# Reordering the second layer's stages around the vector work, and carrying each row's gate through the scatter

## The chip, the cores and the metric

One core of one Trainium2 chip runs the whole program. The metric is the device time of one execution in microseconds (us). The core has five engines with a queue each: PE (matmul; its weight loads are shown as PEld), DVE (vector), ACT (activation), POOL (GpSimd) and SP (which here only starts DMAs). They run side by side and wait for one another on semaphores.

## The reference, cut to what matters

Four blocks follow each other on 4 x 1024 tokens of 128 features. Each adds its result to its input `x`, and each but the first step normalises its input first.

```
x += attention(layernorm(x))          # layer 0: 16 heads, softmax, gates
x += recurrent(layernorm(x))          # layer 0: 4 steps over the batch, then h = tanh(x Wo + c Uo + b)
x += linear_attention(layernorm(x))   # layer 1: 8 heads, chunks, rms-normalised heads, Wo
h  = layernorm(x)                     # layer 1: mixture of experts, 8 experts, top 2
g  = sigmoid(h @ Wg)
out = x + sum over the two best experts e: g[e] * (gelu(h @ W1[e] + b1[e]) @ W2[e] + b2[e])
```

The change touches the end of the recurrent block (`h`), the linear attention and the experts, that is the kernel's last 40% or so.

## The kernel before, in words

The first part (up to about 680 us) computes the softmax attention and the recurrence, and is left alone but for one value of the padding rows. The second part runs on four *units*. A unit is two batches and one half of their tokens: `UNITS = ((0, 0), (2, 0), (0, 1), (2, 1))`, 8 tiles of 128 tokens, in two halves (`.0` and `.1`). The jobs of a unit, in the order of their dependence:

- `h` (PE, 2 x 2 matmuls, tanh on ACT) and `hT` (transpose back, DVE adds it to `x`);
- `ln2`: layernorm on DVE (L1379 takes the statistics, then a chain of some 20 short operations of 8 columns; L1398 applies it to half 0, ACT to half 1);
- `x2T` (transposes), `qf0 qf1 kf0 kf1 v kt0 kt1` (projections, exp on ACT, key transposes), `S` (states, L1742), `A..` (scores, L1758; DVE masks them in L1496, 4 masks of 128x512 for two jobs), `O0 O1` (L1774 and L1783), `on0 on1` (transposes, copied and squared on ACT);
- `rms`: the heads' norm on DVE (L1500 to L1504), `onT`, `wo1` (DVE adds it to `x`, L1508);
- `ln3`: the second layernorm on DVE, into the rows `xrow`; `x3T`, `gate` (exp on ACT), `top2` (DVE, L1520 to L1536: ranks of the experts by pairwise comparison, the two gate values into `gate2`), `pos` (PE sums give every token its place in its expert's list; DVE makes indices of it, L1539 to L1543);
- `rows`: POOL scatters the unit's tokens, twice each, into the DRAM array `xrows`, sorted by expert: 16 indirect DMAs of 128 rows (L1327). A row has 128 features and 4 more columns, of which one holds the row's home, its place in the result.

Behind that the experts work on 39 *tiles* of 256 rows. `list_tiles` (DVE) writes, in three goes, which rows and which expert a tile has: tiles 0 to 8 may run once units 0 and 1 are scattered, 9 to 16 after unit 2, 17 to 38 after unit 3. SP loads a tile's rows (`xg`, 4 buffers). PE transposes them (`turn`), does the up projection (L1693, 8 matmuls) and, one tile later, the down projection (L1678, 16 matmuls). DVE first copies the expert's weights to a fixed place, in `fetch_weights`, which stands in DVE's queue where the tile stands in the order: up weights `w1s`, `b1s`; then the eviction of the result of two tiles before into `ysb` (L1438, bias added; 4 buffers); then down weights `w2s`, `b2s`. POOL works out the homes (`find_homes`, three operations of 2 columns; rows of the padding get a place of their own behind the results) and scatters the results to `yrows` with two indirect DMAs a tile (L1347). SP may load tile `i` into its buffer once `find_homes(i - 4)` has read it.

At the end SP waits for all scatters, loads the two results of every token back from `yrows` (8 DMAs of 512 KB), DVE multiplies each by its gate and adds it (L1556, 64 operations of 128x128), and SP stores the four batches.

`unit_order()` writes the one list `ORDER` by hand. Every engine goes through it and does its share of every job, so the list sets the order on each engine. For unit n and the one before it, o:

```
h(n)  rms(o)  hT(n)  onT(o)  ln2(n)  wo1(o)  x2T(n) and the rest of the front, half 0   ln3(o)
S A00 A01 (n, half 0)   front(n, half 1)   x3T gate (o)   A10 A11 O0 O1 (n, half 0)  S(n, half 1)   top2(o)
A00 A01 (n, half 1)   on0 on1   pos(o)   A10 A11 O0 O1 on0 on1 (n, half 1)   rows(o)
```

In the last unit, tile 0 stands behind `top2` and tile 1 behind `pos`; tiles 2 to 10 stand between the last unit's `rms`, `onT`, `wo1`, `ln3`, `x3T`, `gate`, `top2`, `pos` and its four quarters of `rows`.

## Time and profile before

| | us |
|---|---|
| median of the 3 timed runs | 1161.47 (1161.29 to 1162.0) |
| the profiled execution's own time | 1158.79 |
| its span from first to last instruction | 1156.9 |

| engine | busy us | share of the span |
|---|---|---|
| PE | 961.1 | 83% |
| ACT | 681.1 | 59% |
| DVE | 509.5 | 44% |
| PEld | 508.7 | 44% |
| POOL | 199.0 | 17% |

Shares over the whole span mix the long softmax stage, which the change leaves alone, with the units, the tiles and the end. They say little about the change; the stretches of the rows further down do. The time between the span and the profiled execution's own time (1.9 us) lies around the program.

### The profile page before, as it was taken

Reading aid. Unit: us, or ns where it says so; the run is one execution under the profiler, and the core shown is the slowest. Engines: PE = TensorE matmul, PEld = TensorE weight load, DVE = VectorE, ACT = ScalarE, POOL = GpSimd, SP = SyncE. Lnnn points to the kernel's source line nnn. Section 1 sums busy time; section 2 is a strip of 40 time slices with the busy share of each in tenths; the row PEclk is TensorE's granted clock in tenths of the full one; section 3 lists DMA queues with packets and bytes.
Section 4 is the critical chain, followed back from the end, with each engine's and each line's share of the span. In section 5 each row is a group of like instructions: output and inputs, shape, how many; then the busy total and the mean of one; then the engine's idle time right before and its main releaser. Section 6 shows DMA issues by size and latency. Waiting matters only on the chain. (4 is left out here: it accounts for less than half of the span.)

```text
span 1156.9 us, 19761 instructions
## 1 busy us (share of the span) xinstructions
PE 961.1 (83%) x6558; PEld 508.7 (44%) x6558; DVE 509.5 (44%) x1737; ACT 681.1 (59%) x923; POOL 199.0 (17%) x307
## 2 busy tenths in 40 slices
PE   3289999999999999999999859796978686789970
PEld 2123232333333333333323427574766575689860
DVE  5705243462543534622030452737466455424325
ACT  1078989888888888888888414342524234345530
POOL 2000000000000000000000020005041173777770
PEclk9579999999999999999999889998979798989995
DMA  5300402313023023137000040001001021122216
GB/s 147 138 27 26 158 12 90 104 57 121 18 82 111 0 95 98 54 115 220 1 29 1 1 161 4 1 1 39 1 29 29 10 62 33 53 72 68 70 53 222
DMA packets 55723, 75.61 MB, mean 65 GB/s; under 512 B 6264, under 2 KB 41848, under 8 KB 55384
## 3 DMA queue, kind: packets, MB, share of 16 engines
q1 hardware_dynamic: 50144, 63.23, 17.1%
q0 software_dynamic: 4544, 9.45, 2.3%
q10 hardware_dynamic: 960, 1.97, 0.5%
q8 instruction: 44, 0.72, 0.3%
q14 instruction: 31, 0.25, 0.1%
HBM read 30.97 MB, written 43.58 MB: 64 GB/s over the span
## 5 line engine op out<-in xcount | busy, mean ns | idle before, releaser
L925 ACT ACTIVATE prob<-ps 128x1024 f32<-128x1024 f32 x512 | 494.1, 1023 | 124.9 <-PE ps L1069 119.7
L1083 PE MATMUL ps<-prob,V_st 128*32 128x512 f32 x2048 | 280.1, 620 | 0.1
L1069 PE MATMUL ps<-Q_st,K_st 32*128 32x512 f32 x1024 | 204.4, 506 | 37.4 <-ACT prob L925 22.5
L1069 PEld LDWEIGHTS ps<-Q_st,K_st 32*128 32x128 f32 x1024 | 78.9, 185 | 189.6 <-ACT prob L925 149.7
L580 POOL COPY V_st<-VG 128x256 f32<-128x256 f32 (+1 forms) x16 | 6.7, 421 | 569.5 <-PE ps L1083 552.4
L1693 PE MATMUL ps<-xgT,w1s 128*128 128x256 f32 x312 | 83.8, 417 | 25.0 <-issue 23.0
L1347 POOL DMA_INDIRECT yrows<-ysb,home_int x78 | 81.0, 1039 | 47.6 <-DVE ysb L1438 17.9
L1585 ACT ACTIVATE XX<-ps,b1s 128x256 f32<-128x256 f32 x156 | 63.4, 470 | 42.5 <-PE ps L1693 38.8
L1327 POOL DMA_INDIRECT xrows<-xrow,idx x64 | 63.7, 996 | 111.9 <-DVE idx L1543 94.3
L1678 PEld LDWEIGHTS ps<-w2s,XX 128*128 128x128 f32 x624 | 77.7, 196 | 2.5
L1693 PEld LDWEIGHTS ps<-xgT,w1s 128*128 128x128 f32 x312 | 61.9, 209 | 35.0 <-issue 25.0
L1678 PE MATMUL ps<-w2s,XX 128*128 128x128 f32 x624 | 77.2, 278 | 0.0
L1083 PEld LDWEIGHTS ps<-prob,V_st 128*32 128x32 f32 x2048 | 40.7, 109 | 65.2 <-issue 63.4
L814 DVE COPY OT<-ps 128x512 f32<-128x512 f32 x32 | 22.0, 688 | 90.0 <-PE ps L1083 89.8
L1496 DVE TENSOR_TENSOR Am<-ps,const_sb 128x512 f32<-128x512 f32 x64 | 39.8, 684 | 39.0 <-PE ps L1758 38.4
L666 DVE TENSOR_TENSOR qk<-ps,bqkvg 128x256 f32<-128x256 f32 x28 | 11.9, 424 | 78.4 <-PE ps L982 73.0
L1438 DVE TENSOR_TENSOR ysb<-ps,b2s 128x256 f32<-128x256 f32 x39 | 16.5, 423 | 65.2 <-PE ps L1678 65.2
L1573 ACT ACTIVATE xgT<-ps 128x256 f32<-128x256 f32 x39 | 14.8, 382 | 50.9 <-PE ps L1668 50.8
L1569 ACT ACTIVATE oT<-ps 128x512 f32<-128x512 f32 x16 | 9.6, 597 | 58.8 <-PE ps L1783 58.8
L824 DVE RECIPROCAL rden<-ps 128x16 f32<-128x16 f32 x32 | 8.1, 253 | 73.2 <-PE ps L1137 73.2
L1569 ACT ACTIVATE QK<-ps,fb 128x512 f32<-128x512 f32 x32 | 22.0, 687 | 25.9 <-PE ps L1723 25.9
L1758 PE MATMUL ps<-QK 32*128 32x128 f32 x512 | 31.8, 306 | 3.6 <-DVE Am L1496 3.6
(298 smaller groups left out, 1200.9 us busy)
## 6 DMA issues: line engine op xcount, KB each, us to landing
xrows<-pad SPq DMA_DIRECT2D x8, 2376.0 KB, 9.5
qk_rows<-split SPq DMA_DIRECT2D x14, 512.0 KB, 3.4
Q_st<-qk_rows SPq DMA_DIRECT2D x64, 96.0 KB
K_st<-qk_rows SPq DMA_DIRECT2D x60, 96.0 KB
xg<-xrows SPq DMA_DIRECT2D x39, 132.0 KB, 2.2
w<-in_w SPq DMA_DIRECT2D x2, 2048.0 KB, 9.8
qk_rows<-split SPq DMA_DIRECT2D x14, 256.0 KB, 3.4
QK<-yrows SPq DMA_DIRECT2D x4, 512.0 KB, 4.9
```

The lines of the kernel that those rows point to most:

```text
L814: v.tensor_copy(OT[:, qh], O[:, qh]).then_inc(o_copied, 1)
L925: act.activation(prob[:, n % PROBS], S[:, n % 2], ACT.Exp).then_inc(probs_ready, 1)
L1069: mm = pe.matmul(S[:, n % 2, j], K_st[rows, i, kt * P:(kt + 1) * P], Q_st[rows, i, qh * HN:(qh + 1) * HN], start=True, stop=True)
L1083: mm = pe.matmul(O[VW * j:VW * (j + 1), qh], V_st[:, i, kt, j], prob[:, (2 * slot + j // 2) % PROBS, j % 2], start=(kt == 0), stop=(kt == ...
L1327: pool.indirect_dma_start(xrows[:], bass.IndirectOffsetOnAxis(ap=idx[:, k, a * HT + t:a * HT + t + 1], axis=0), xrow[:, k, a, t], None).th ...
L1347: pool.indirect_dma_start(yrows[:], bass.IndirectOffsetOnAxis(ap=home_int[:, s, t:t + 1], axis=0), ysb[:, s, t], None).then_inc(y_placed[s ...
L1496: v.tensor_tensor(Am[:, cp, 2 * jp + j].rearrange("p c g q -> p (c g) q"), ps[:, k].rearrange("p (m q) -> p m q", q=P), causal.unsqueeze(1 ...
L1569: act.activation(to, ps[:, k], func, **more).then_inc(free[k], 1)
L1585: ins = act.activation(hid(i, f), ps[:, k, (f % 2) * MT:(f % 2 + 1) * MT], ACT.Gelu_apprx_tanh, bias=b1s[:, i % 2, f:f + 1])
L1678: mm = pe.matmul(ps[:, k, t * D:(t + 1) * D], hid(i, f)[:, t * P:(t + 1) * P], w2s[:, i % 2, f], start=(f == 0), stop=(f == FT - 1))
L1693: mm = pe.matmul(ps[:, k, (f % 2) * MT:(f % 2 + 1) * MT], w1s[:, i % 2, f * P:(f + 1) * P], xgT[:, i % 2], start=True, stop=True)
L1758: mm = pe.matmul(ps[:, ks[j], at_col:at_col + P], Kf[rows, a, g, cols], Qf[rows, a, g, cols], start=True, stop=True)
```

## The change

What it does, part by part:

- **Order of the units.** `h` of the next unit goes ahead of the last part of the current one, `hT` between its `O0.1` and `O1.1`, so `ln2(n)` is the first job of unit n. `rms(o)`, `onT(o)`, `wo1(o)`, `ln3(o)`, `x3T`, `gate` and `top2` of the unit before follow, further apart from one another. `rms`, `ln3` and `top2` are split in two jobs each (`rms2`, `ln3n`, `top2n`).
- **Weights.** `fetch_weights` becomes `fetch_up` and `fetch_down`, jobs of their own in the list, some of them ahead of the vector work that stood before a tile.
- **Rows.** All four quarters of `rows` stand together behind `pos`, in the last unit too; the second list of tiles stands right behind them.
- **Homes and gates.** The home is written as an integer, the two gates of a token go into column D + 1 of its two rows and travel with the scatter. `find_homes` is gone; DVE copies home and gate of a tile into one of 8 slots (`keep_home`, two copies of 2 columns). `output` multiplies the result with the gate: a second DVE operation of 128x256. SP waits for `keep_home(i - 4)` on DVE.
- **Padding.** A padding row's home lies beyond the array, and the scatter has a bounds check that leaves such rows out.
- **End.** Two additions of 128x1024 for every batch stand in the place of 16 multiply-and-adds.

```diff
 UT = 2 * HT
+NOWHERE = 1 << 20
+HOMES = 2 * XG
...
+    def fetch(*numbers):
+        for i in numbers:
+            order.extend((("fetch_up", i, None), ("fetch_down", i, None)))
+
+    put(0, "h.0", "h.1", "hT.0", "hT.1")
     for n in range(len(UNITS)):
         o, last = n - 1, n == len(UNITS) - 1
-        put(n, "h.0", "h.1")
-        put(o, "rms")
-        put(n, "hT.0", "hT.1")
-        put(o, "onT.0", "onT.1")
-        put(n, "ln2")
+        put(n, "ln2", "x2T.0", "x2T.1", *per_half(0, *FRONT1[1:]))
+        put(o, "rms", "rms2", "onT.0", "onT.1")
+        put(n, "S.0", "A00.0", "A01.0")
+        put(n, *per_half(1, *FRONT1[1:]))
         put(o, "wo1.0", "wo1.1")
-        put(n, "x2T.0", "x2T.1", *per_half(0, *FRONT1[1:]))
-        put(o, "ln3")
+        put(n, "A10.0", "A11.0")
+        put(o, "ln3", "ln3n")
         if last:
             order.append(("list", 0, None))
-        put(n, "S.0", "A00.0", "A01.0")
-        put(n, *per_half(1, *FRONT1[1:]))
+            fetch(0)
+        put(n, "O0.0", "O1.0", "S.1", "A00.1", "A01.1")
         put(o, "x3T.0", "x3T.1", "gate")
-        put(n, "A10.0", "A11.0", "O0.0", "O1.0", "S.1")
-        put(o, "top2")
+        put(n, "on0.0", "on1.0")
+        put(o, "top2", "top2n")
         if last:
+            fetch(1)
             tile(0)
-        put(n, "A00.1", "A01.1", "on0.0", "on1.0")
+        put(n, "A10.1", "A11.1")
+        put(n + 1, "h.0", "h.1")
         put(o, "pos")
+        if o >= 0:
+            rows(o, 0, 1, 2, 3)
         if last:
-            rows(o, 0, 1)
-            tile(1)
-        put(n, "A10.1", "A11.1", "O0.1", "O1.1", "on0.1", "on1.1")
-        if 0 <= o and not last:
-            rows(o, 0, 1, 2, 3)
-    rows(o, 2)
-    tile(2)
-    rows(o, 3)
-    put(n, "rms")
-    tile(3)
-    put(n, "onT.0", "onT.1")
-    order.append(("list", 1, None))
-    tile(4)
-    put(n, "wo1.0", "wo1.1", "ln3")
-    tile(5)
-    put(n, "x3T.0", "x3T.1")
-    tile(6)
-    put(n, "gate")
-    tile(7)
-    put(n, "top2")
-    tile(8)
-    put(n, "pos")
-    rows(n, 0, 1)
-    tile(9)
-    rows(n, 2)
-    order.append(("list", 2, None))
-    tile(10)
-    rows(n, 3)
-    tile(*range(11, NTL))
+            order.append(("list", 1, None))
+        put(n, "O0.1")
+        put(n + 1, "hT.0", "hT.1")
+        put(n, "O1.1", "on0.1", "on1.1")
+    tile(1)
+    order.append(("fetch_up", 2, None))
+    put(n, "rms")
+    order.append(("fetch_down", 2, None))
+    tile(2)
+    order.append(("fetch_up", 3, None))
+    put(n, "rms2")
+    order.append(("fetch_down", 3, None))
+    tile(3)
+    put(n, "onT.0", "onT.1")
+    fetch(4)
+    tile(4)
+    put(n, "wo1.0", "wo1.1", "ln3")
+    fetch(5)
+    tile(5)
+    put(n, "ln3n")
+    fetch(6)
+    tile(6)
+    put(n, "x3T.0", "x3T.1")
+    fetch(7)
+    tile(7)
+    put(n, "gate")
+    fetch(8)
+    put(n, "top2")
+    tile(8)
+    put(n, "top2n")
+    fetch(9)
+    put(n, "pos")
+    rows(n, 0, 1, 2, 3)
+    tile(9)
+    order.append(("list", 2, None))
+    for i in range(10, NTL):
+        fetch(i)
+        tile(i)
     return order
...
-                            sp.wait_ge(homes, 3 * (i - XG) + 2)
+                            sp.wait_ge(homes, i - XG + 1)
...
-                def find_homes(i):
...
                 def place_results(i):
                     s = i % XG
-                    pool.wait_ge(homes, 3 * i + 3)
+                    pool.wait_ge(homes, i + 1)
                     wait_free(pool, f"dn.{i}")
                     for t in range(MT // P):
-                        pool.indirect_dma_start(yrows[:], bass.IndirectOffsetOnAxis(ap=home_int[:, s, t:t + 1], axis=0),
-                                                ysb[:, s, t], None).then_inc(y_placed[s], 16)
+                        pool.indirect_dma_start(yrows[:], bass.IndirectOffsetOnAxis(ap=home_int[:, i % HOMES, t:t + 1], axis=0),
+                                                ysb[:, s, t], None, bounds_check=2 * NT * P - 1, oob_is_err=False).then_inc(y_placed[s], 16)
...
                     if i >= XG:
                         v.wait_ge(y_placed[i % XG], 32 * (i // XG))
-                    v.tensor_tensor(ysb[:, i % XG], ps[:, k, 0:MT // P * D].rearrange("p (t d) -> p t d", d=D),
-                                    b2s[:, i % 2].unsqueeze(1).to_broadcast([P, MT // P, D]), ALU.add).then_inc(free[k], 1)
-
-                def fetch_weights(i):
+                    v.wait_ge(homes, i + 1)
+                    s.did(v.tensor_tensor(ysb[:, i % XG], ps[:, k, 0:MT // P * D].rearrange("p (t d) -> p t d", d=D),
+                                          b2s[:, i % 2].unsqueeze(1).to_broadcast([P, MT // P, D]), ALU.add))
+                    v.tensor_tensor(ysb[:, i % XG], ysb[:, i % XG], gate_kept[:, i % HOMES].unsqueeze(2).to_broadcast([P, MT // P, D]), ALU.mult).then_inc(free[k], 1)
+
+                def keep_home(i):
+                    product(f"xT.{i}")
+                    if i >= HOMES:
+                        v.wait_ge(y_placed[i % XG], 32 * ((i - HOMES) // XG + 1))
+                    v.tensor_copy(gate_kept[:, i % HOMES], xg[:, i % XG, :, D + 1:D + 2].rearrange("p t o -> p (t o)"))
+                    v.tensor_copy(home_int[:, i % HOMES], xg[:, i % XG, :, D:D + 1].rearrange("p t o -> p (t o)").bitcast(I32)).then_inc(homes, 1)
+
+                def fetch_up(i):
...
+                    if i >= 1:
+                        keep_home(i - 1)
+
+                def fetch_down(i):
                     if i >= 2:
                         output(i - 2)
...
-                        s.did(v.tensor_reduce(gate2[:, :, u], placed[:], AX_X, ALU.add))
+                        s.did(v.tensor_reduce(xrow[:, :, :, :, D + 1:D + 2].rearrange("p k a t o -> p k (a t o)"), placed[:], AX_X, ALU.add))
...
+                keep_home(NTL - 1)
                 output(NTL - 2)
                 output(NTL - 1)
 
                 for b in range(B):
                     v.wait_ge(y_back[b], 32)
-                    for k in range(2):
-                        for t in range(TB):
...
+                    mine = X[:, b * TB:(b + 1) * TB]
+                    s.did(v.tensor_tensor(mine, mine, yback[b][:, 0], ALU.add))
+                    ins = v.tensor_tensor(mine, mine, yback[b][:, 1], ALU.add)
                     ins.then_inc(y_added, 1)
```

## Rows read from the trace of the kernel before

**Rows 1.** Stretches: length; busy (x) of PE, PEld, DVE, ACT, POOL; clock; DMA share, GB/s

```profile
695.13:745.73 50.60, 43.14 (x424) 32.73 (x425) 23.69 (x74) 19.14 (x38) 0.00 (x0) 0.97 0.01 1
745.73:810.14 64.41, 51.60 (x457) 39.89 (x457) 36.49 (x125) 21.84 (x45) 17.22 (x19) 0.87 0.06 18
810.14:872.63 62.49, 51.55 (x462) 39.89 (x462) 36.12 (x123) 21.86 (x45) 16.93 (x19) 0.86 0.06 18
872.63:933.54 60.91, 49.14 (x462) 38.98 (x462) 30.73 (x111) 23.72 (x50) 11.59 (x18) 0.86 0.08 22
933.54:988.96 55.42, 38.26 (x239) 33.99 (x240) 30.59 (x126) 21.05 (x48) 28.61 (x47) 0.88 0.15 46
988.96:1035.51 46.55, 37.20 (x225) 33.45 (x225) 17.14 (x73) 15.81 (x40) 35.12 (x52) 0.89 0.20 62
1035.51:1120.65 85.14, 83.99 (x568) 77.56 (x568) 31.92 (x125) 43.43 (x109) 61.75 (x110) 1.00 0.22 67
```

**Rows 2.** PE in order of time in units 1 and 2, with idle before

```profile
777.29 1.72 PE L1758 MATMUL ps<-QK 32*128 32x128 f32 x32
...
782.83 0.20 PE L1813 MATMUL ps<-selb,upto 128*128 128x64 bf16 x1 [2.79 <-DVE selb L1531]
...
785.09 3.27 PE L1758 MATMUL ps<-QK 32*128 32x128 f32 x32 [1.87 <-DVE Am L1496]
...
802.06 1.25 PE L1656 MATMUL ps<-const_sb,sq 128*128 128x128 f32 x8 [1.28 <-DVE sq L1504]
...
810.14 1.77 PE L1656 MATMUL ps<-const_sb,xn 128*128 128x128 f32 x8 [4.69 <-DVE xn L1398]
```

**Rows 3.** DVE alone: `hT`+`ln2`, `ln3`, `list` 0, `top2`, a `fetch_weights`; last PE alone: `O1.1`, `on`

```profile
738.14:745.71 7.57, 6.91 (x36) 1.00 0.00 0
873.88:880.23 6.35, 5.69 (x33) 0.87 0.01 4
880.18:884.02 3.84, 3.35 (x23) 1.00 0.00 0
904.69:910.05 5.36, 5.08 (x13) 0.65 0.10 25
960.68:962.10 1.42, 1.35 (x7) 0.50 0.00 0
...
728.08:731.64 3.56, 3.43 (x53) 1.00 0.02 5
```

**Rows 4.** PE in order of time among the tiles, with idle before

```profile
961.28 3.46 PE L1693 MATMUL ps<-xgT,w1s 128*128 128x256 f32 x8 [7.28 <-issue]
...
994.91 3.65 PE L1693 MATMUL ps<-xgT,w1s 128*128 128x256 f32 x8 [1.98 <-issue]
...
1013.48 0.69 PE L1668 MATMUL ps<-const_sb,xg 128*128 128x128 f32 x2 [5.02 <-DMA xg<-xrows]
```

**Rows 5.** Groups of instructions from 600 us on: scatter, eviction, a reduction of 1024 columns

```profile
L1347 POOL DMA_INDIRECT yrows<-ysb,home_int x78 | 81.0, 1039 | 47.6 <-DVE ysb L1438 17.9 <-POOL home_int L1340 14.9 <-issue 14.8
...
L1438 DVE TENSOR_TENSOR ysb<-ps,b2s 128x256 f32<-128x256 f32 x39 | 16.5, 423 | 65.2 <-PE ps L1678 65.2
...
L1500 DVE TENSOR_REDUCE rr<-sq 128x64 f32<-128x1024 f32 x4 | 4.9, 1220 | 22.4 <-ACT st_act L1626 22.4
```

**Rows 6.** The end in order of time

```profile
1120.69 0.42 DVE L1438 TENSOR_TENSOR ysb<-ps,b2s 128x256 f32<-128x256 f32 x1 [1.36 <-PE ps L1678]
...
1127.36 0.96 POOL L1347 DMA_INDIRECT yrows<-ysb,home_int  x1 [0.30 <-issue]
1128.63 0.96 POOL L1347 DMA_INDIRECT yrows<-ysb,home_int  x1 [0.31 <-issue]
1130.99 1.77 SPq L1289 DMA_DIRECT2D QK<-yrows  x4
...
1144.56 8.73 DVE L1556 SCALAR_TENSOR_TENSOR XX<-w,gate,XX 128x128 f32<-128x128 f32 x32
```

**Rows 7.** The stretch of the last loads, as in the first group

```profile
1132.00:1144.00 12.00, 0.00 (x0) 0.00 (x0) 8.03 (x30) 0.00 (x0) 0.00 (x0) 0.50 1.01 385
```

More of the change, by code:

```diff
@@ L197, in unit_order @@
     return order
 ORDER = unit_order()
+ALONE = ("list", "rows", "fetch_up", "fetch_down", "ln2", "ln3", "ln3n", "rms", "rms2", "top2", "top2n")
 class Banks:
@@ L356, in build @@
                 late += [(f"{job}.{u}.{a}.{j}", k) for j, k in enumerate(next(pair))]
-            elif job not in ("ln2", "ln3", "rms", "top2"):
+            else:
                 late.append((f"{job}.{u}.{a}", next(turns)))
@@ L1512, in _ @@
                         statistics(u, w8[:, 1])
+                    elif job == "ln3n":
+                        scales(w8[:, 1])
                         s.wait()
@@ L1592, in _ @@
                         continue
-                    if job in ("list", "rows"):
+                    if job in ALONE and job not in ("ln2", "ln3n"):
                         continue
```

63 lines of the change are left out of this document (25 added, 38 removed).

## Prediction

> **What bounds the kernel now.** I read the page first: slices 24 to 39 are where the change acts. Then the stretches [rows 1], cut where each unit's `x2T` starts (695.13, 745.73, 810.14, 872.63), at the up projections of tiles 2, 9 and 17 (933.54, 988.96, 1035.51) and at the last down projection. The reader is to see three regimes.
>
> In the units PE is busy 51.6 of 64.4 and of 62.5 us at a mean clock of 0.87, and DVE 36 [rows 1]: neither is full, they take turns. PE's order in time says on what [rows 2]: the next unit's `x2T` waits 4.69 us for `ln2`; `pos` waits 2.79 us for `top2`, and the scores behind it 1.87 us for masks that stand behind `top2` in DVE's queue; `onT` waits 1.28 us for `rms`. After the `top2` gap the same 32 matmuls take 3.27 us where they took 1.72 before it: that is the clock, granted at half.
>
> From tile 2 to 17 seven and eight tiles take 55.4 and 46.6 us. From tile 17 on 22 tiles take 85.1 us, 3.87 each, with PE busy 83.99 and the clock at 1.00 [rows 1]: there PE is the bound. So some 28 and 16 us are lost before tile 17: 7.28 us where the weights of tile 5 stand behind `ln3` in DVE's queue (the up projection then takes 3.46 us, nearly a whole tile at full clock), 1.98 behind the third list, 5.02 for a load of rows [rows 4]. That load waits for `find_homes`, which stands behind eight row scatters on POOL.
>
> The end is a chain with PE idle: the last eviction starts at 1120.69, POOL's last scatter only at 1128.63, the loads at 1130.99, DVE multiplies and adds until 1153.3, the last store ends the span at 1156.9 [rows 6].
>
> **The change part by part.** Against the profiled execution (1158.8 of its own, 1156.9 of span).
>
> *Unit 0 to unit 1.* `rms`, `onT` and `wo1` of unit 0 leave this stretch, and `hT(1)` no longer stands behind `rms`. That takes about 3.3 us of PE work (24 small matmuls), the `rms` wait (as 1.28) and about 1 us of `ln2`'s gap: 50.6 to 45.1, **-5.5**. The PE work is paid back in unit 3, below.
>
> *Units 1 and 2.* Idle in the first is 64.41 - 51.60 = 12.8 [rows 1]. Of it 2.79 + 1.87 + 1.28 go: `top2` now has `on`, `A10`, `A11` and the next `h` of PE work over it, `rms` has `x2T` and seven projections. `ln2` stays exposed in part: its chain with `hT`'s additions is 7.57 us, and over it lie only `O1.1`, `on0.1`, `on1.1`, 3.56 us [rows 3], so some 4 us are left of the 4.69. The other idle time, 12.8 - 4.69 - 5.94 = 2.2, stays. Of the busy time I take off 3.5 for the clock that the `top2` gap cost (1.55 on the scores alone [rows 2], as much again on the 80 matmuls behind). So 48.1 + 4 + 2.2 = 54.3, and 0.7 for handshakes that I can't see: 55. **-9.4 and -7.5**. Below, nothing that PE does can shrink further: 52 if `ln2` costs no clock. Above, 59: `ln2`'s slip is passed on and `ln3n`'s rows come late for `x3T`. I stay near the low end, since DVE's 36 us leave it room in 55.
>
> *Unit 3 up to tile 2.* Here DVE has everything: behind its masks `ln3` 6.35, the first list 3.84, a fetch 1.42, state and masks 3.2, `top2` 5.36, a fetch, masks 2.5, `pos`, the second list 3.84 [rows 3], with two fetch starts of 0.7: some 31 us in a row while PE has about 28. `turn(0)` waits for a bank that DVE's late masks hold, and `O1.1` for masks behind the second fetch. With some 23 us ahead of it and the last eviction chain behind, tile 2 comes at 58 to 59 in place of 60.9: **-2**. Bounds: -6 (the lists hide) and +3 (each stall also costs clock).
>
> *Tiles 2 to 9.* `rms` in two parts costs little now. `ln3` is split about a tile, but both halves still stand ahead of a fetch: 1.3 of additions, 2.6 of statistics, a fetch start of 1.3 leave a hole of 4.3 before tile 5, and `scales` with the normalising (3.4) ahead of fetch 6 one of 3.1, where 7.28 was. `top2` and `top2n` (5.36) still lie between fetch 8 and 9, over one tile of 3.87. Summed, 46 us of work and waits and 4 of clock for 55.4: **-5**, between -10 and 0.
>
> *Tiles 9 to 17.* Fetch 9 now comes before `pos`, and fetch 10 behind `pos` and the third list: 8.4 us from fetch 9 to fetch 10, a hole of 4.6. SP's loads no longer wait for POOL. But all 16 row scatters now stand in one block on POOL, 16 x 1.27 = 20.3 us (start to start [rows 6]), ahead of the results of tile 7. Late next are the result buffers: `output(11)` needs tile 7's scattered (28.7 us after tile 9's start), it stands in `fetch_down(13)`, and fetch 14, for tile 14, behind it. So tile 14 starts at about 31.7 where 25.6 was due: 6 us and 2.6 of clock. Total 47.8 for 46.55: **+1**, between -5 and +6.
>
> *Tiles 17 to 38.* PE has 3.87 us a tile. DVE was busy 31.92 of 85 us, 1.45 a tile [rows 1], and gets a multiplication (0.42, as the eviction [rows 5]), a wait and two copies of about 0.17: 2.3, still behind PE's work; behind the waiting `output` stand only weights that have a tile's time in hand. POOL falls from two scatters and three small operations to two scatters, 2.54. **0**. If PE's cover were gone, it would be 0.8 x 22 = 18.
>
> *The bounds check.* The trace has no checked scatter; the nearest row is the unchecked one, 1.04 us and 1.27 start to start [rows 5, 6]. Below nothing: fewer rows are written, but the issue is what costs. Up to 1.93 it is hidden by PE in a tile. I take 1.27.
>
> *From the last matmul to the loads.* Without `find_homes` POOL isn't behind. Eviction and multiplication end at 1121.6; tile 37's two scatters end at 1122.4, tile 38's start then and at 1123.7; the load followed the last start by 2.36 [rows 6]: 1126.0 for 1130.99, **-5**.
>
> *Loads, additions, stores.* Before 25.9 us. The loads fill the DMA engines for 12 us (share 1.01, 385 GB/s) and end 13 us after SP's first [rows 6, 7]. Two additions of 1024 columns are 2.5 (1.22 each, from the reduction [rows 5]), the last store 3.6: 19.1 if the stores of the first batches slip in between, and 20.5 if four stores of 1.4 us follow the loads. I take 19.8: **-6.1**.
>
> The Trainium skill (DMA: Bandwidth & Descriptors, Queues, rings and completion order) says that every DMA engine consumes an issuer's descriptors in ring order. By that the first batches' stores wait for all loads, which gives the 20.5; without it 19.1. Before, with the vector work behind the loads, no row decides it.
>
> Sum: -5.5 - 9.4 - 7.5 - 2 - 5 + 1 + 0 - 5 - 6.1 = -39.5, from 1158.8 to 1119.3. The median stands 2.7 above the profiled execution: **1122**.
>
> **The rivals.**
>
> *The vector queue eats the order's gain.* Everything that was hidden is on DVE in one order; one late job passes on. For it: in unit 3 the sum is DVE's already. Against it: 36 of 55 us. Cycles of 59 in the units, 0 in unit 3 and among the tiles: -5.5 - 5.4 - 3.5 + 1 - 11.1 = -24.5, time 1137. Chance 0.2.
>
> *The holes close better.* If the lists and `ln3` hide and the results' buffers don't stall, the units take 53, unit 3 gives 6, the tiles 10 and 5: -58, time 1103. For it: PE's work is all that remains. Against it: single fetches stand visibly behind vector chains. Chance 0.09.
>
> *The reordering does nothing, only the end gains.* The gaps move but stay: -11, time 1150. Against it: `top2` demonstrably gets cover. Chance 0.04.
>
> *Slower: the checked scatter.* If the check makes a scatter longer than 1.93 us, POOL bounds 22 tiles, and each 0.1 us costs 4.4. With the three scatters of the end in a row (47 in all, 2 us of these for the first 0.66) it takes back the 39.5 at (39.5 - 2) / 47 = 0.80 above 1.93, that is at 2.73 us; at 3.0 the time is 1174. The trace speaks neither way, but it would have to be more than double. Chance 0.05.
>
> The forecast keeps 0.62.
>
> **How the numbers follow.** The forecast's own range is 1112 to 1132 (units 53 to 58, unit 3 and tiles by half their bounds, end by 1.5). The range 1108 to 1139 leaves out the end-only and slower cases and parts of the outer two. Within 0.2% (2.3 us) is what a measurement of this kernel can't tell from no change. Faster by more: 0.94; slower: 0.05; the rest 0.01.
>
> **What would show it.** Right: `x2T` to `x2T` of 54 to 56 us with one gap of about 4; no wait for DVE before `pos` in units 1 and 2; holes before tiles 5, 6 and 10, and one before 14 with DVE waiting for scattered results; 22 tiles still in 85 us; loads 5 to 6 us after the last matmul, then some 20. Wrong: a checked scatter above 1.9 us; DVE without idle time in units 1 and 2; loads of rows late.

## The result, and the profile after

| | kernel before | kernel after |
|---|---|---|
| median | 1161.38 us (1157.75 to 1162.0, 4 runs) | 1103.68 us (1102.56 to 1107.84, 4 runs) |
| profiled execution, span | 1156.9 | 1100.8 |

The change makes the kernel faster: ratio 0.9523, 95% interval 0.949 to 0.9555. The forecast was 1122, its range 1108 to 1139, so the time came out below the range.

The first view is the one of [rows 1] for the kernel after: length of the stretch, busy time of PE, PEld, DVE, ACT, POOL, then clock, DMA share and GB/s. The cuts are the same: each unit's `x2T`, the up projections of tiles 2, 9 and 17, the last down projection.

```profile
688.59:733.28 44.69, 39.61 (x400) 30.09 (x400) 18.61 (x59) 17.93 (x36) 0.00 (x0) 0.96 0.00 1
733.28:788.52 55.24, 49.93 (x457) 37.53 (x457) 36.45 (x125) 21.53 (x45) 7.12 (x8) 0.87 0.02 8
788.52:843.98 55.46, 50.01 (x461) 37.61 (x462) 36.47 (x123) 21.63 (x45) 17.92 (x20) 0.87 0.07 22
843.98:900.58 56.60, 51.77 (x486) 41.27 (x486) 39.69 (x149) 24.59 (x52) 14.27 (x17) 0.87 0.10 29
900.58:946.81 46.23, 35.91 (x242) 32.36 (x240) 30.33 (x124) 20.92 (x47) 28.53 (x29) 0.93 0.21 60
946.81:992.99 46.18, 36.16 (x224) 33.00 (x224) 22.50 (x101) 15.83 (x40) 32.53 (x33) 0.85 0.26 74
992.99:1074.91 81.92, 81.92 (x568) 77.15 (x568) 43.86 (x193) 43.46 (x109) 42.44 (x45) 1.00 0.21 59
```

Set beside the prediction's terms:

| stretch | before | after | measured | predicted |
|---|---|---|---|---|
| unit 0 to 1 | 50.60 | 44.69 | -5.9 | -5.5 |
| unit 1 to 2 | 64.41 | 55.24 | -9.2 | -9.4 |
| unit 2 to 3 | 62.49 | 55.46 | -7.0 | -7.5 |
| unit 3 to tile 2 | 60.91 | 56.60 | -4.3 | -2 |
| tiles 2 to 9 | 55.42 | 46.23 | -9.2 | -5 |
| tiles 9 to 17 | 46.55 | 46.18 | -0.4 | +1 |
| tile 17 to the last matmul | 85.14 | 81.92 | -3.2 | 0 |
| last matmul to the first load | 10.34 | 6.09 | -4.3 | -5 |
| first load to the end | 25.91 | 19.80 | -6.1 | -6.1 |
| sum, from unit 0's `x2T` on | 461.8 | 412.2 | -49.6 | -39.5 |

The spans differ by 56.1 us, 6.5 more than the sum. These lie ahead of unit 0's `x2T` (at 695.13 and 688.59), in code that the change doesn't touch. They aren't put down to the change: other executions of the same two kernels (below) have it at 689.71 before and 693.78 after, the other way round.

PE in order of time in units 1 to 3 of the kernel after, the rows that answer to [rows 2]:

```profile
733.28 1.97 PE L1680 MATMUL ps<-const_sb,xn 128*128 128x128 f32 x8 [3.90 <-DVE xn L1405]
...
769.84 2.87 PE L1782 MATMUL ps<-QK 32*128 32x128 f32 x32
...
788.52 1.97 PE L1680 MATMUL ps<-const_sb,xn 128*128 128x128 f32 x8 [3.98 <-DVE xn L1405]
...
843.98 1.97 PE L1680 MATMUL ps<-const_sb,xn 128*128 128x128 f32 x8 [4.34 <-DVE xn L1405]
```

The waits for `top2`, for the masks behind it and for `rms` are gone, and `ln2` keeps about 4 us of its gap, as forecast. The scores at 769.84 still take 2.87 us where the same 32 take 1.72 at full clock, so the clock is still granted low there in units 1 and 2 (0.58 on average over 769.84 to 771.64). What made it fall, with the `top2` gap gone, no run asks.

PE among the tiles, which answers to [rows 4]:

```profile
921.87 3.75 PE L1717 MATMUL ps<-xgT,w1s 128*128 128x256 f32 x8 [4.57 <-issue]
925.41 2.78 PE L1702 MATMUL ps<-w2s,XX 128*128 128x128 f32 x16
...
928.25 1.89 PE L1717 MATMUL ps<-xgT,w1s 128*128 128x256 f32 x8
...
946.81 2.96 PE L1717 MATMUL ps<-xgT,w1s 128*128 128x256 f32 x8 [0.54 <-ACT xgT L1597]
...
954.26 1.97 PE L1717 MATMUL ps<-xgT,w1s 128*128 128x256 f32 x8 [1.83 <-issue]
...
977.37 3.75 PE L1717 MATMUL ps<-xgT,w1s 128*128 128x256 f32 x8 [7.94 <-issue]
```

Tile 5 waits 4.57 us and then its up projection runs at a granted clock of 0.50 (3.75 us, where 1.89 is the usual). Tile 6, at 928.25, doesn't wait at all. Tile 9, at 946.81, runs slowly too (2.96 us, 0.70 over the tile). Tile 10 waits 1.83 us and tile 14 7.94.

The end, which answers to [rows 6]: last evictions with their multiplications, last scatters, loads, additions and stores.

```profile
1074.96 0.43 DVE L1446 TENSOR_TENSOR ysb<-ps,b2s 128x256 f32<-128x256 f32 x1 [0.90 <-PE ps L1702]
1075.42 0.43 DVE L1448 TENSOR_TENSOR ysb<-ysb,gate_kept 128x256 f32<-128x256 f32 x1
...
1077.46 0.98 POOL L1353 DMA_INDIRECT yrows<-ysb,home_int  x1 [0.30 <-issue]
1078.74 0.98 POOL L1353 DMA_INDIRECT yrows<-ysb,home_int  x1 [0.30 <-issue]
1081.00 1.77 SPq L1307 DMA_DIRECT2D QK<-yrows  x4
...
1085.92 1.23 DVE L1583 TENSOR_TENSOR XX<-XX,QK 128x1024 f32<-128x1024 f32 x1 [10.08 <-DMA QK<-yrows]
...
1088.44 8.77 SPq L1310 DMA_DIRECT2D out_rows<-XX  x4
...
1095.59 1.22 DVE L1584 TENSOR_TENSOR XX<-XX,w 128x1024 f32<-128x1024 f32 x1
```

A checked scatter takes 0.98 us and 1.28 from start to start, against 0.96 and 1.27 [rows 6]. POOL follows DVE at once, the additions take 1.22 to 1.23, and the loads to the end take 19.8 us.

### The profile page after: what moved, and what is told of

The parts are those of the page before. It is cut to its first block and busy times, and to the rows that moved or that the text cites. A ratio compares the mean times of both kernels' runs of the same rounds, so it can differ in the third digit from the quotient of the medians.

```text
span 1100.8 us, 19780 instructions
## 1 busy us (share of the span) xinstructions
PE 944.0 (86%) x6558; PEld 499.4 (45%) x6558; DVE 523.1 (48%) x1798; ACT 680.1 (62%) x923; POOL 168.1 (15%) x190
## 5 line engine op out<-in xcount | busy, mean ns | idle before, releaser
L1102 PE MATMUL ps<-prob,V_st 128*32 128x512 f32 x2048 | 275.5, 610 | 0.1
L1088 PE MATMUL ps<-Q_st,K_st 32*128 32x512 f32 x1024 | 203.2, 501 | 37.7 <-ACT prob L944 23.2
L1717 PE MATMUL ps<-xgT,w1s 128*128 128x256 f32 x312 | 80.6, 405 | 15.5 <-issue 14.7
L1353 POOL DMA_INDIRECT yrows<-ysb,home_int x78 | 77.6, 994 | 57.8 <-DVE ysb L1448 39.6
L1001 PEld LDWEIGHTS ps<-wqkvg,xnT 128*128 128x128 f32 x96 | 14.3, 188 | 40.2 <-issue 39.4
```

The lines of the kernel that those rows point to most:

```text
L1088: mm = pe.matmul(S[:, n % 2, j], K_st[rows, i, kt * P:(kt + 1) * P], Q_st[rows, i, qh * HN:(qh + 1) * HN], start=True, stop=True)
L1102: mm = pe.matmul(O[VW * j:VW * (j + 1), qh], V_st[:, i, kt, j], prob[:, (2 * slot + j // 2) % PROBS, j % 2], start=(kt == 0), stop=(kt == ...
L1353: pool.indirect_dma_start(yrows[:], bass.IndirectOffsetOnAxis(ap=home_int[:, i % HOMES, t:t + 1], axis=0), ysb[:, s, t], None, bounds_chec ...
L1717: mm = pe.matmul(ps[:, k, (f % 2) * MT:(f % 2 + 1) * MT], w1s[:, i % 2, f * P:(f + 1) * P], xgT[:, i % 2], start=True, stop=True)
```

## The experiments

The comparisons below are by stretch, since a stretch shows an effect of 1 us that the medians (interval 0.2 to 0.5%) don't. The columns are the stretches of the table above, the last one the time from unit 0's `x2T` to the end.

### The two halves of the change, each alone

`order_only` has the new order of jobs and the weights fetched ahead, with `find_homes`, the unchecked scatters and the old end. `gates_only` has the reverse: the old order with the homes and gates kept from the rows, the checked scatter and the plain additions.

```
order_only:  unit_order() of after; fetch_up/fetch_down, rms2, ln3n, top2n; rest of before
gates_only:  unit_order() of before; keep_home, multiply at eviction,
             bounds_check=..., plain additions; rest of before
```

> The new order and the weights fetched ahead, with homes still found on POOL, gates applied at the end, padding written as before. Theory (the order's gain stands alone in the units, but rows wait for find_homes): x2T to x2T 45, 55, 55 us; tiles 17 to 38 still 3.87 us each; tiles 9 to 17 longer than the 46.6 of before, since find_homes now stands behind 16 row scatters; end as before (36 us from the last matmul). Time about 1132. Rival (the homes don't matter to the order): 9 to 17 in 46 us or less, pace 3.73, time about 1120. First part of the program, untouched: unit 0's x2T at 695 if its time belongs to the old program, anywhere within 7 us if it is chance.

> The old order with the new homes, gates, checked scatter and plain additions. Theory (POOL's find_homes set the pace of the row loads): units as before (64, 62 us), tiles 17 to 38 in 82 us (3.73 each) in place of 85, tiles 9 to 17 some 5 us shorter than 46.6, last matmul to end 26 in place of 36. Time about 1142. Rival (PE set the pace, homes only matter at the end): 85 us for tiles 17 to 38, time about 1150. Unit 0's x2T anywhere between 688 and 696 if the first part's 6.5 us are chance; near 689 if the new padding column causes them.

Both kernels ran again beside them:

> The kernel before once more, unchanged. If the 6.5 us of the first part are chance between executions, its unit 0 x2T starts elsewhere than 695.1 by some us, at another clock between 100 and 600 us; if they belong to the program, it starts at 695 again.

> The changed kernel once more, unchanged. Chance: unit 0's x2T starts elsewhere than 688.6 by some us. Program: at 688 to 689 again. From there to the end 412 us within 1 in either case. Time 1103.7 within 3.

| | units (3) | to tile 2 | 2 to 9 | 9 to 17 | 17 to last | to load | to end | from `x2T` |
|---|---|---|---|---|---|---|---|---|
| control_before | 177.6 | 60.89 | 55.41 | 46.54 | 84.82 | 9.14 | 26.06 | 460.5 |
| order_only | 156.0 | 56.52 | 56.86 | 50.94 | 81.93 | 9.01 | 25.96 | 437.3 |
| gates_only | 177.8 | 60.56 | 53.86 | 39.96 | 81.92 | 6.09 | 19.66 | 439.8 |
| control_after | 155.4 | 56.58 | 46.27 | 46.14 | 81.92 | 6.07 | 19.90 | 412.3 |

Times: order_only 1129.35 us (ratio 0.9742, 0.9699 to 0.9785), gates_only 1137.98 (0.9823, 0.9772 to 0.9873), control_after 1106.51 (0.954, 0.9491 to 0.9588), control_before 1151.96 in a single run, beside 1159.38 in the median of 7. From `x2T` on the order gives 23.2 us and the gates 20.7; the two together give 48.2, 4.3 more than the sum. In the tiles they don't add up at all. From 2 to 9 the order alone costs 1.5, the gates alone give 1.6, and both give 9.1. From 9 to 17 the gates alone give 6.6, the order alone costs 4.4, and both give 0.4. My expectation for the order alone had 3.87 us a tile behind tile 17, and that was wrong too: 81.93 us is 3.72 a tile.

### What held the old pace of 3.87 us a tile

Three kernels. `homes_first` is the kernel before with two calls on POOL exchanged. `pool_work` is the kernel after with three small operations a tile put back on POOL, on private buffers, awaited by nobody. `pool_work_awaited` has SP's load of rows wait for them as before.

```
 elif job == "tile":            # homes_first
+    find_homes(u)
     if u >= 2:
         place_results(u - 2)
-    find_homes(u)
```

> The kernel before, with one change: on POOL the three operations that find the homes of tile u stand ahead of the scatters of tile u-2, not behind them. Theory A: the load of the rows came late because it waited for those operations behind two scatters: the stretch from tile 17 to the last matmul goes from 85 us to about 82, the time down by 3 or a little more. Theory B: the length of POOL's loop set the pace: 85 us again, no change in the time.

> The kernel after, with three small operations a tile put back on POOL on private buffers for which nobody waits (about 1.1 us a tile, as the ones that the change took out). Theory A: POOL's own loop (two scatters and the three operations) is what held the old pace of 3.87 us a tile: the stretch from tile 17 to the last matmul goes from 81.9 back to about 85 us, the time up by 3. Theory B: the pace was held by the wait of the row load for these operations, or by their place behind the scatters: 81.9 as now.

> As pool_work, with the three operations reading the fetched rows, and the load of the rows of tile i+4 waiting for those of tile i, as the kernel before did. Theory A (POOL's loop): as pool_work, about 85 us. Theory B (the wait of the load): about 85 us here while pool_work stays at 81.9. Theory C (neither, since order_only had both and ran at 81.9): 81.9 in both, and the old pace hung on how DVE's and POOL's work met.

| | 2 to 9 | 9 to 17 | 17 to last | to load | time, ratio |
|---|---|---|---|---|---|
| homes_first | 55.41 | 45.66 | 81.92 | 11.55 | 1157.77, 0.9984 (0.9962 to 1.0006) |
| pool_work | 45.67 | 46.80 | 88.75 | 18.08 | 1122.5, 0.9696 (0.9644 to 0.9749) |
| pool_work_awaited | 57.03 | 52.88 | 89.66 | 11.94 | 1141.85, 0.9853 (0.9804 to 0.9902) |

In `homes_first` the stretch goes from 84.8 to 85.1 us to 81.92, as theory A has it, but the place in the queue can't be the cause alone: `order_only` has the old place and 81.93. POOL's round differs too. The groups of POOL's instructions from tile 17 on (busy us, mean ns, then idle time before them and who ended it), in the kernel before:

```profile
L1347 POOL DMA_INDIRECT yrows<-ysb,home_int x44 | 46.5, 1056 | 19.1 <-POOL home_int L1340 11.3 <-issue 7.8
L1336 POOL TENSOR_SCALAR unused<-xg 128x2 f32<-128x2 f32 x22 | 7.1, 321 | 1.4
```

and in `homes_first`:

```profile
L1347 POOL DMA_INDIRECT yrows<-ysb,home_int x44 | 45.3, 1031 | 19.1 <-POOL home_int L1340 11.3 <-issue 7.8
L1336 POOL TENSOR_SCALAR unused<-xg 128x2 f32<-128x2 f32 x22 | 5.4, 244 | 1.4
```

In both POOL waits for no other engine: all its idle time is its own (11.3 us between the last of the three operations and the scatter, 7.8 between scatters). So it runs round after round. The shortest rounds are 3.69 to 3.70 us in both (1052.89 to 1056.59 for L1336 in `homes_first`), the mean from tile 17 to 38 is 3.88 before and 3.77 in `homes_first`. The instructions take 1.2 + 1.7 = 2.9 us more in the kernel before, and the stretch 3.2. Some of what lengthened them shows in DVE and POOL in order of time, in the kernel before:

```profile
1082.86 1.08 POOL L1347 DMA_INDIRECT yrows<-ysb,home_int  x1 [0.53 <-POOL home_int L1340]
...
1086.41 0.43 DVE L1447 COPY w1s<-w 128x512 f32 x1 [0.68 <-issue]
1086.56 1.23 POOL L1347 DMA_INDIRECT yrows<-ysb,home_int  x1 [0.51 <-POOL home_int L1340]
```

The first scatter of a round takes 1.22 to 1.24 us when it starts 0.14 to 0.16 us into DVE's copy of `w1s`, and 1.08 to 1.11 where it starts 0.27 us or more into it or outside, as at 1082.86. In the kernel before that happens in eight of the seventeen rounds from 1035 to 1100, in `homes_first` in none of the eleven from 1035 to 1074. But it isn't the whole cause: `control_before`, the same kernel, took 84.82 us with one such scatter in 22 rounds. Its mean round was 3.81 us.

What held PE is the load of rows, which waits for POOL. SP's list of waits for this stretch (in total, times, longest) names POOL, in the kernel before:

```profile
SPq L1282 <- POOL unused L1338: 52.3, 19, 3.9
```

It names POOL for 49.7 us in 19 waits in `homes_first` too, where PE runs at its own 3.73, so this list alone proves nothing: SP has little else to do than wait. Whether the loads come late shows on PE. In this stretch its matmuls and weight loads wait for `xg` for 3.2 us in 7 waits in the kernel before and for 4.4 us in 9 in `control_before`, and never in `homes_first`, `order_only` and the kernel after. A load lands 2.2 us after it is issued (median). From tile 19 on, the transposes of tile `i` start 2.3 to 2.8 us after the second operation of `find_homes(i - 4)` in the kernel before, as soon as the rows are there. In `homes_first` and `order_only` they start 3.4 to 4.8 us after it.

So two things held the old pace: a POOL round longer than PE's 3.73 us, and a lead of POOL over PE too short to absorb it. `homes_first` and `order_only` have mean rounds of 3.77 and 3.78 us, also longer than PE's, and a lead 1 to 2 us greater, which lasts for 22 tiles. How much each counts is argued from these rows; no run sets the lead, or the phase between DVE and POOL, alone.

The time of `homes_first` shows nothing of these 3 us. POOL stays behind: six scatters in a row end the work, and the first load comes 1.2 to 2.4 us later after the last matmul. Unit 3 took 3.3 us more in the profiled execution, with the same waits on PE, and its matmuls say why:

```profile
866.47 3.78 PE L1723 MATMUL ps<-xn2T,wqf 128*128 128x512 f32 x4
...
887.85 3.00 PE L1758 MATMUL ps<-QK 32*128 32x128 f32 x32
```

In the kernel before these take 2.53 and 1.72 us. No wait ahead of them differs; the granted clock was 0.50 and 0.53 over them in this execution, and 0.77 and 1.00 in the kernel before.

`pool_work` cost 6.8 us in the stretch, not 3. POOL in order of time:

```profile
1073.31 0.35 POOL L1356 TENSOR_SCALAR unused<-spare 128x2 f32<-128x2 f32 x1
...
1074.97 1.08 POOL L1368 DMA_INDIRECT yrows<-ysb,home_int  x1 [0.78 <-POOL spare_int L1360]
1076.36 1.05 POOL L1368 DMA_INDIRECT yrows<-ysb,home_int  x1 [0.30 <-issue]
1077.43 0.26 POOL L1356 TENSOR_SCALAR unused<-spare 128x2 f32<-128x2 f32 x1
```

A round is 4.12 us here and 88.75 / 22 = 4.03 on average. Theory A (POOL's loop) holds, and no load waits for it: it reaches PE through the result buffers (DVE waits 23.7 us in 20 waits ahead of its evictions for something other than PE's result). But this round isn't the old loop with a check added. `pool_work` also waits for the third operation ahead of each pair of scatters, and the time between the two is 0.78 us for the old 0.51, 5.8 us more in 22 tiles. Whether the check or that wait costs it is not shown, and so neither is what the three operations beside checked scatters would have cost without the wait. In the kernel after POOL waits for DVE for 30 of the 82 us. Taking `find_homes` off POOL ended its hold on the pace and left it this room. `pool_work_awaited` adds the loads' wait: only 0.9 us more in this stretch, but 11.4 and 6.1 more in those before it, where PE waits for `DMA xg<-xrows`, up to 14.1 us at once.

### What couples the two halves in tiles 2 to 9

`order_only` lost there what both together gain. In its trace POOL does sixteen row scatters from 897.84 on, in one block, and then:

```profile
917.56 0.95 POOL L1345 DMA_INDIRECT xrows<-xrow,idx  x1 [0.30 <-issue]
918.55 0.26 POOL L1354 TENSOR_SCALAR unused<-xg 128x2 f32<-128x2 f32 x1
...
919.29 4.05 SPq L1301 DMA_DIRECT2D xg<-xrows  x2
...
921.57 0.69 PE L1700 MATMUL ps<-const_sb,xg 128*128 128x128 f32 x2 [8.72 <-DMA xg<-xrows]
```

`find_homes(1)` comes at 918.55, behind the block. SP's load of tile 5's rows, which reuses tile 1's buffer, goes out behind its second operation. PE waits 8.72 us for it. `order_homes_ahead` keeps everything of `order_only` and puts these operations ahead of what stands before them:

```
 if job == "rows":
+    if a == 0 and u >= 2:
+        find_homes({2: 1, 3: 9}[u])
     place_rows(u, a)
 elif job == "tile":
+    if u not in (1, 9):
+        find_homes(u)
     if u >= 2:
         place_results(u - 2)
-    find_homes(u)
```

> order_only (new order, old homes on POOL), with the three operations that find a tile's homes taken ahead of what stands before them on POOL: those of tile 1 ahead of unit 2's sixteen row scatters, those of tile 9 ahead of unit 3's, those of every other tile ahead of the result scatters of two tiles before. Theory A: order_only lost most of what the new order gives in the stretch from tile 2 to tile 9 (56.9 us against 46.2 with the new gates) since the load of the rows of tile 5 waits for the homes of tile 1, and these stand behind that block; then the stretch goes to 46 to 49 us, that from tile 9 to 17 from 50.9 to 46 to 48, and the time down by about 10 to 14 to about 1117. Theory B: the load is late since POOL and the queue are busy with the scatters themselves: 54 to 57 us again, and no change in the time.

From 2 to 9 it took 46.27 us, to the tenth the 46.23 of the kernel after, and from 9 to 17 47.46; 425.0 from `x2T` on, where `order_only` had 437.3. The time was 1121.07 (ratio 0.966, 0.9614 to 0.9706). Theory A holds: the coupling is three small operations at the wrong place of POOL's queue. POOL's load as such costs next to nothing in this stretch.

### What the vector work in tiles 2 to 9 costs

`ln3_whole` puts `ln3n` ahead of the weights of tile 5. `fetch_first` fetches those weights ahead of `ln3` (its mark for PE goes to a buffer of its own). `no_multiply` leaves out the multiplication at the eviction.

```
 put(n, "wo1.0", "wo1.1", "ln3")    # ln3_whole     put(n, "wo1.0", "wo1.1")   # fetch_first
+put(n, "ln3n")                                    +fetch(5)
 fetch(5)                                          +put(n, "ln3")
 tile(5)                                           -fetch(5)
-put(n, "ln3n")                                     tile(5)
 fetch(6)                                           fetch(6)
                                                    put(n, "ln3n")
```

> The kernel after, with the second half of the last unit's normalisation (the inverse root and its four rows) directly behind the first half, ahead of the weights of tile 5, and not behind them. Theory A: in this stretch what stands on VectorE ahead of the weights of a tile is paid one for one: the hole ahead of tile 5 grows from 4.57 by the 3.6 us of that half to about 8.1, part of it comes back since tile 6 has no such work before it, and the stretch from tile 2 to tile 9 goes from 46.2 to 48.5 to 50. Theory B: the half only changes place, tiles 5 and 6 together take as long as now: 46.2 and no change in the time.

> The kernel after, with the weights of tile 5 fetched ahead of the last unit's ln3 and those of tile 6 between its halves. In the trace of the kernel after VectorE sits idle for 3.3 us ahead of ln3, waiting for the projection, and the weights of tile 5 come 5.8 us later. Theory A: tile 5 then follows the projection without the hole of 4.57 us and without its slow clock (3.75 us in place of 1.9), and tile 6 waits for 1 to 3 us: the stretch from tile 2 to tile 9 goes from 46.2 to about 41, the time down by 4 to 6. Theory B: the hole only moves ahead of tile 6, with its slow clock: 45 to 47 us, no change.

> The kernel after without the multiplication by the gate at the eviction (it leaves the gates out of the result). Theory A: those 38 operations of 0.42 us on VectorE are hidden behind TensorE but at a few places where VectorE's queue is late for the next tile's weights: ahead of tiles 5 and 10 nothing, since the weights w1 stand ahead of it, at the end 0.4 us; the time down by 0.4 to 1. Theory B: VectorE's queue decides tiles 2 to 17, and each multiplication in it is paid: eight tiles by 0.42 = 3 us less and more.

| | 2 to 9 | 9 to 17 | to load | from `x2T` | time |
|---|---|---|---|---|---|
| after | 46.23 | 46.18 | 6.09 | 412.2 | 1103.68 |
| ln3_whole | 49.37 | 46.29 | 6.09 | 415.3 | 1106.74 |
| fetch_first | 47.75 | 45.47 | 6.09 | 413.7 | 1107.39 |
| no_multiply | 46.66 | 45.16 | 5.62 | 410.7 | 1104.68 |

`ln3_whole`: the hole ahead of tile 5 is 7.48 us, 2.9 more, and the stretch is 3.1 longer (theory A). The split of `ln3` is worth 3.1 us. `fetch_first` failed. PE in order of time:

```profile
928.99 1.97 PE L1719 MATMUL ps<-xgT,w1s 128*128 128x256 f32 x8 [1.51 <-issue]
...
934.06 0.66 PE L1682 MATMUL ps<-const_sb,xrow 128*128 128x128 f32 x4 [1.32 <-DVE xrow L1407]
...
937.01 1.09 PE L1682 MATMUL ps<-const_sb,xrow 128*128 128x128 f32 x4 [2.29 <-ACT onT L1595]
```

Tile 5's hole is down to 1.28 us (on ACT) and its clock is full, but the same work is late for tile 6 (1.51), then for the rows' transposes (1.32 and 2.29), and tile 7 takes the slow clock (3.62 us). With tile 5's these waits are 6.4 us, for 4.57 and 0.78 at the same places of the kernel after. It only moved the stall, as theory B said. `no_multiply`: 1.5 us less in the sum of stretches and none of it in tiles 2 to 9, so costing the multiplication at nothing was nearly right. One multiplication is paid whole, the one between the fetches of tiles 9 and 10, which are 0.46 us closer.

### The hole ahead of tile 14

`rows_spread` puts unit 3's row scatters in three parts again; `deeper` has 6 result buffers and 12 kept homes and gates, with the waits that go with them; `both` is `deeper` with `fetch_first`.

```
 put(n, "pos")                      # rows_spread
-rows(n, 0, 1, 2, 3)
+rows(n, 0, 1)
 tile(9)
+rows(n, 2)
 order.append(("list", 2, None))    # then fetch(10), tile(10), rows(n, 3), tile 11 on

-HOMES = 2 * XG                     # deeper
+YB = 6
+HOMES = 12
-ysb = pb("ysb", [P, XG, MT // P, D])
+ysb = pb("ysb", [P, YB, MT // P, D])
```

> The kernel after, with the last unit's sixteen row scatters in three parts again (quarters 0 and 1 ahead of tile 9, quarter 2 behind it, quarter 3 behind tile 10) as in the kernel before. Theory A: the 7.94 us hole ahead of tile 14 comes of that block on POOL, which holds the result scatters of tiles 7 and 8 back until the result buffers are full. Then the stretch from tile 9 to tile 17 goes from 46.2 us to about 40 (40.0 was measured with the old order and the new gates), the time by 6 to 7 us to about 1098. Theory B: the stall only moves, since the list of the last tiles and their loads come behind the last quarter whatever its place: 46 us again, and no change in the time.

> The kernel after, with 6 result buffers in place of 4 (and 12 kept homes and gates in place of 8). In the run with the last unit's row scatters in three parts the stall of tiles 9 to 17 mostly moved (1.67 and 3.95 us in place of 7.94), so it is no matter of their order. Theory A: POOL's backlog is the cause: 16 row scatters of 1.28 us are 20.5 us, a tile leaves 3.73 - 2.56 = 1.17 us to work them off, and VectorE can run ahead of POOL only as far as there are result buffers. Two more are worth up to 7.5 us: the hole ahead of tile 14 goes to 0 to 1, the stretch from tile 9 to tile 17 to 38.5 to 40, the time down by 6 to 7.5. Theory B: the hole comes back behind tile 16, as far as the backlog lasts: the stretch from tile 17 to the last matmul grows from 81.9 by what the one before it gains.

> fetch_first and deeper together. If both theories A hold, the gains lie in stretches apart and add up: from the first x2T to the end 412 - 5 - 7 = about 400 us, the time about 1092. If either only moves its stall, the gain is the other's alone.

| | 2 to 9 | 9 to 17 | 17 to last | from `x2T` | time, ratio |
|---|---|---|---|---|---|
| rows_spread | 46.28 | 44.86 | 81.92 | 410.8 | 1104.19, 0.9543 (0.9494 to 0.9593) |
| deeper | 46.28 | 37.53 | 81.92 | 403.9 | 1097.79, 0.9468 (0.944 to 0.9497) |
| both | 47.73 | 41.01 | 81.92 | 408.1 | 1100.53, 0.9513 (0.9471 to 0.9556) |

In the kernel after, DVE and POOL ahead of tile 14:

```profile
969.35 0.96 POOL L1345 DMA_INDIRECT xrows<-xrow,idx  x1 [0.30 <-issue]
970.62 1.00 POOL L1353 DMA_INDIRECT yrows<-ysb,home_int  x1 [0.30 <-issue]
...
973.22 0.98 POOL L1353 DMA_INDIRECT yrows<-ysb,home_int  x1 [0.30 <-issue]
974.27 0.42 DVE L1446 TENSOR_TENSOR ysb<-ps,b2s 128x256 f32<-128x256 f32 x1 [9.64 <-issue]
...
976.72 0.43 DVE L1465 COPY w1s<-w 128x512 f32 x1 [0.73 <-issue]
```

The last row scatter starts at 969.35, tile 7's results go out behind it, and only then may DVE evict tile 11 (it waited 9.64 us) and fetch tile 14's weights at 976.72. Spreading the rows only split the hole (1.67 and 3.95 us), so its theory A fell for the most part (-1.3 us in the stretch for -6): the backlog is as long, wherever it lies. Two more buffers took it away. DVE's waits in `deeper` from 951 to 995, tile 9 to a little past the start of tile 18's, have no line left for scattered results:

```profile
DVE ysb L1447 <- PE ps L1703: 9.5, 8, 2.7
DVE w1s L1466 <- issue: 5.5, 8, 0.7
```

The stretch took 37.53 us, 8.6 less: the 7.9 of hole and 2.4 of slow clock go, and tile 10 takes 1.7 us more (5.48 for 3.81) at a granted clock of 0.69. Tile 10 starts 7.45 us after tile 9 in both kernels. The backlog didn't come back behind tile 17.

`both` shows that the gains don't add up: a hole of 3.24 us returns ahead of tile 16, and ahead of it DVE waits 4.71 us for scattered results again. The block of row scatters lies as far behind tile 9's start as in `deeper`, but tile 11 comes 11.3 us after tile 9 for 12.9 there, since tile 10 runs at full clock. So six buffers only just sufficed in `deeper`, and by these rows part of what made them suffice is that slow tile. `deeper` is the fastest kernel of all, at 1097.79; the interval of its ratio overlaps that of the kernel after at the edge, and the stretch carries the verdict.

## Why the prediction was wrong, point by point

The direction and five of the nine terms held; the sum was 10 us short, from four terms.

**Units 0 to 2: right.** -5.9, -9.2, -7.0 for -5.5, -9.4, -7.5. `ln2`'s gap is 3.90 to 4.34 us, 4 was forecast. That `order_only` has the same (156.0 for 155.4) shows the order as the cause.

**Unit 3, -4.3 for -2.** The step was "some 31 us in a row while PE has about 28". DVE's chain from `ln3` to the end of the second list took 29.6 us in the kernel after (868.38 to 897.98), and 24.4 us stand ahead of it for the 23 taken. What was off is the end: tile 2 comes 2.6 us behind the chain, where 4 to 5 were left for it. PE's waits in the stretch sum up to 4.6 us, for 11.6 before, and 2.6 us more of busy time stand against that. Of the two places named, `turn(0)` waits 0.45 us for its bank and `O1.1` not at all; 2.71 us lie at a place not named, `on0.0`, whose bank DVE's state operations behind the first fetch hold. The second list costs nothing, since PE has work over it. `order_only` has the gain of 4.4 without the gates.

**Tiles 2 to 9, -9.2 for -5: the step that failed.** The prediction has "a hole of 4.3 before tile 5" and "one of 3.1" before tile 6, and then "4 of clock" besides. The first measured 4.57. The second didn't exist: tile 5 ran its matmuls at a granted clock of 0.50 and 0.67, 3.75 and 2.78 us for 1.9 and 1.95, and in these 6.2 us until 928.03 DVE did `ln3n` and the copy of tile 6's weights (done at 927.1). I counted the slow clock as a cost and computed the next hole under a tile at full clock. At full clock tile 5 would have ended about 2.6 us sooner, and PE would have waited some 1.5 us for those weights (an estimate from these rows). So the double count explains about half of the 3.1. The rest is DVE's work priced too long, and tile 5's slow clock cost PE about 2.6 us where 4 were added.

That a slow tile is cover shows without an estimate at tile 10, 1.83 us of hole for the 4.6 of the prediction. In `deeper` tile 9 had the full clock:

```profile
950.96 1.97 PE L1718 MATMUL ps<-xgT,w1s 128*128 128x256 f32 x8 [0.55 <-ACT xgT L1598]
...
958.41 3.51 PE L1718 MATMUL ps<-xgT,w1s 128*128 128x256 f32 x8 [3.48 <-issue]
```

From tile 9 to tile 10 it is 7.45 us there, and 7.45 in the kernel after, where tile 9 is slow. The same distance, within 0.01, stands in `control_after`, `ln3_whole`, `fetch_first`, `rows_spread` and `both`, while tile 9's up projection takes 1.96 to 3.75 us and the hole ahead of tile 10 goes from 3.48 down to 0.47. DVE's queue sets the distance (7.45 from fetch to fetch, for 8.4 in the prediction; 6.99 in `no_multiply`, with one multiplication less in it), and the clock only decides how much of it PE shows as busy.

The reading of the kernel before was off here too: "some 28 and 16 us are lost before tile 17" counts unit 3's own matmuls as lost, while PE was idle for 17.2 and 9.4 us [rows 1]. And no step said that the order needs `find_homes` out of the way here: `order_homes_ahead` shows that this is worth 10.6 us with the new order, and `order_only` that without it the order is worth nothing.

**Tiles 9 to 17, -0.4 for +1.** The block of rows, the wait of `output(11)` and the hole before tile 14 came as forecast, larger (7.94 for 6) and with tile 10 earlier by about 1 us. `deeper` shows that the full result buffers are the cause.

**Tiles 17 to 38, -3.2 for 0: mis-read.** "There PE is the bound", I wrote, from PE busy 83.99 of 85.14 [rows 1]. The same 568 matmuls were busy 81.92 in the kernel after: the busy time of pipelined matmuls held lateness within it. POOL's busy time in the same row of [rows 1], 61.75 of 85.14, didn't look like a bound, but with the idle time of its own between its instructions (19.1 and 4.7) it is the whole stretch. Two kernels with the old operations, shorter rounds and more lead of POOL ran at 81.92 and 81.93, one with longer rounds at 88.75. The prediction saw the loads' wait for `find_homes` at 1013.48 and didn't ask for it here.

**The bounds check: right.** 0.98 us and 1.28 start to start, 1.27 was taken. The bound of 1.93 for which PE hides it presupposes a POOL with nothing else to do; in `pool_work` 1.1 us of small work, and a wait for it, made POOL bound the tiles.

**The end: right.** 6.09 for "5 to 6", and 19.8 for 19.8. The 19.8 was the middle between two readings of the stores (19.1 and 20.5), so that it fits to the tenth is luck. By the Trainium skill (DMA: Bandwidth & Descriptors, Queues, rings and completion order) an engine works off an issuer's descriptors in order, so the stores should wait for all the loads. The trace agrees in the main. The first store is issued at 1088.44, the last batch's additions wait for its load until 1094.33, and in the 4.7 us behind 1094.3 the engines move 340 GB/s, that is 1.6 of the 2.1 MB of all four stores (1.8 to the end of the span, so some 0.3 went before):

```profile
1088.00:1094.30 6.30, 0.00 (x0) 0.00 (x0) 5.31 (x5) 0.00 (x0) 0.00 (x0) 0.50 1.03 363
1094.30:1099.00 4.70, 0.00 (x0) 0.00 (x0) 2.45 (x2) 0.00 (x0) 0.00 (x0) 0.50 1.13 340
```

(stretches of the end of the kernel after, columns as in the first view). The 20.5 computed from that rule was 0.7 too high. It isn't that a store is faster than the 1.4 us taken: at 340 GB/s one of 0.52 MB takes 1.5 us. Part of them had gone before the last load ended.

**What stays open.** The terms account for 10 of the 18 us between 1122 and 1104. The rest is the untouched first part and the executions: the profiled executions of the kernel before took 1158.8 and 1151.96, its medians in four sets beside the experiments were 1159.2 to 1160.6. Why they lie up to 8 us above its profiled ones, when the kernel after has medians of 1103.68 and 1106.51 beside profiled 1102.56 and 1107.94, no profile shows. The missing terms alone would have put the forecast at 1112, inside the range.

The rival "the holes close better" gave 1103 and is nearest to the time, though not by its own reasons: the units took 55 us and not 53, and the results' buffers did stall.

## What to carry to other kernels

- When a stall also costs clock, the slow tile behind it covers the next piece of late work. Lay the queues out in time with the slow durations in place; don't add a hole and its clock for each late item.
- A PE that is 98% busy isn't proof that PE sets the pace. An engine whose idle time is all its own overhead is full, whatever its busy share. Whether it holds PE is seen in what PE waits for (here the loaded rows), not in the long waits of the queue that issues the loads: those are there at either pace.
- Two changes that touch one in-order queue can be worth nothing alone and 9 us together. Before an order is rejected, look whether the gain is held by three small operations that stand behind a block. And a block that overruns a ring of buffers is cured by depth sooner than by spreading it.

## What the hardware showed that I had not expected

- A checked scatter costs as much as an unchecked one when it follows another (0.98 and 0.96 us). In `pool_work` it starts after 0.77 to 0.81 us of idle time behind an operation of POOL's own, where the unchecked one in the kernel before has 0.51 to 0.53. But `pool_work` also waits for that operation explicitly, so this difference isn't shown to be the check's.
- POOL's instructions vary in length with where DVE's stand: a scatter that starts 0.14 to 0.16 us into a copy of 512 columns takes 1.22 to 1.24 us for 1.08. The small TENSOR_SCALAR (L1336) takes between 0.24 and 0.58 in the kernel before, and DVE's copy of `w1s` 0.43 or 0.68 in `homes_first`; that these come of the other engine is not shown. The sum was 2.9 us in 22 tiles between two kernels, enough to matter where POOL's round is 0.04 to 0.15 us longer than PE's.
- The granted clock isn't the same from execution to execution for the same instructions: in unit 3 of `homes_first` two groups took 3.78 and 3.00 us that took 2.53 and 1.72 in the kernel before, with no difference in what PE waited for. With what else the stretch held that made 3.3 us. Ahead of unit 0's `x2T` the kernels of this study lay between 687.07 and 695.13, the same kernel up to 5.4 us apart.
